# Mixing: the first decay chunk right behind the projections, the first two groups' block operand written by ScalarE, and the tokenizer's weight chunks queued behind the patches

## The edit

- Mixing, TensorE: the next turn's transposes (`front`) and the query-key product move from before the decay chunks to behind the first and the second chunk; the first chunk waits for two fewer reads of the projections' buffers.
- Mixing, ScalarE: for groups 0 and 1 it writes `att_block`, with three copies of `att` a group, each scaled by a column of a 0/1 mask that is one on the rows of one sequence. SyncE's transfers remain for groups 2 to 7.
- Tokenizer: SyncE loads the patches of the turn after next before each weight chunk, so chunk c is queued behind patches c + 2. ScalarE takes the chunk's high part between the first and the second root of the following turn; VectorE takes the low part behind the moments of z.

```diff
@@ -202,12 +202,12 @@
                     sp.dma_start(patches[:, half, :], io["patches"][2 * i + half]).then_inc(patches_loaded[half], 16)
 
             load_patches(0)
+            load_patches(1)
             with sp.Fori(0, SPLITS) as c:
-                load_patches(c + 1)
+                load_patches(c + 2)
 
                 sp.wait_ge(low_done, c + 1)
                 sp.dma_start(raw[:, :, :], io["in_proj"].rearrange("(k p) (c n) -> c p k n", p=128, n=COLS)[c]).then_inc(raw_loaded, 16)
-            load_patches(PAIRS - 1)
 
         @block.scalar
         def _(act):
@@ -247,8 +247,11 @@
             act.dma_start(norm[:, :], io["norm_w"]).then_inc(out_loaded, 16)
             act.dma_start(raw_out[:, :, :], io["out_proj"].rearrange("(m p) n -> p m n", p=128)).then_inc(out_loaded, 16)
 
-            def turn(i):
+            def turn(i, split=False):
                 std_of(i + 1, mv, std, 0)
+                if split:
+                    act.wait_ge(raw_loaded, 16 * i)
+                    act.copy(w_hi[:, :, bass.ds((i - 1) * COLS, COLS)], raw[:, :, :]).then_inc(high_done, 1)
                 std_of(i, mv2, std2, 1)
                 turned_high(i + 1)
 
@@ -256,12 +259,10 @@
             whole = SPLITS * 128 * (zeros.shape[1] // E)
             rest = to_clear[whole:].rearrange("(p s) e -> p (s e)", p=128)
             act.dma_start(rest, zeros[:, 0:rest.shape[1]]).then_inc(cleared, 16)
+            turn(0)
             with act.Fori(0, SPLITS) as i:
                 act.dma_start(to_clear[0:whole].rearrange("(c p s) e -> c p (s e)", p=128, c=SPLITS)[i], zeros[:, :]).then_inc(cleared, 16)
-                turn(i)
-                act.wait_ge(raw_loaded, 16 * i + 16)
-                act.copy(w_hi[:, :, bass.ds(i * COLS, COLS)], raw[:, :, :]).then_inc(high_done, 1)
-            turn(PAIRS - 2)
+                turn(i + 1, True)
             act.wait_ge(out_loaded, 32)
             for m in range(Z_TILES):
                 act.activation(w_out[:, m, :], raw_out[:, m, :], ACT.Copy, scale=norm[:, m:m + 1])
@@ -331,12 +332,12 @@
             def turn(i, last, split=False):
                 if not last:
                     front_normed(i + 1)
-                if split:
-                    split_low(i - 1)
                 z_moments(i, 0)
                 z_moments(i, 1)
                 if not last:
                     turned_low(i + 1, 0)
+                if split:
+                    split_low(i - 1)
                 v.wait_ge(z_std_ready, i + 1)
                 step(v.reciprocal(rstd2[:, :], std2[:, :]))
                 z_normalized(i, 0)
@@ -1354,6 +1355,7 @@
         one = sb("one", [R, 1])
         table = sb("table", [1, 1])
         mark = sb("mark", [1, 2])
+        seq_of = sb("seq_of", [R, R])
 
         index = sb("index", [R, 2, 2], U32)
         gathered = sb("gathered", [R, 2, 2, E])
@@ -1455,6 +1457,7 @@
         vals_ready = sem("vals_ready")
         block_zero = sem("block_zero")
         marked = sem("marked")
+        block_by_act = sem("block_by_act")
         block_ready = [sem(f"block_ready{p}") for p in range(2)]
         y_ps_ready = sem("y_ps_ready")
         y_read = sem("y_read")
@@ -1478,7 +1481,8 @@
                        (dtl_bias[:, :], io["dtl_bias"].partition_broadcast(R)), (dt_bias[:, :], io["dt_bias"].partition_broadcast(R)),
                        (factor[:, HEADS:DTL], io["factor"].partition_broadcast(R)), (a_log[:, :], io["a_log"].partition_broadcast(R)),
                        (out_bias[:, :], io["out_bias"].partition_broadcast(R)),
-                       (causal[:, :], io["causal"]), (odd[:, :], io["odd"])]
+                       (causal[:, :], io["causal"]), (odd[:, :], io["odd"]),
+                       (seq_of[:, :], io["block_of"])]
 
         const_casts = [(level_of[:, :, :], io["level_of"])]
         all_consts = 16 * len(const_loads)
@@ -1498,11 +1502,10 @@
 
             def spread(i, g):
 
-                if g == 0:
+                if g == 2:
                     sp.wait_ge(att_ready, DC * (i + 1) + 2)
-                if g >= 2:
-
-                    sp.wait_ge(y_ps_ready, GROUPS * i + g - 1)
+
+                sp.wait_ge(y_ps_ready, GROUPS * i + g - 1)
                 for b in range(SPT):
                     rows = slice(b * SEQ, (b + 1) * SEQ)
                     sp.dma_start(att_block[rows, g % 2, b], att[rows, g]).then_inc(block_ready[g % 2], 16)
@@ -1512,7 +1515,7 @@
 
                     sp.wait_ge(residual_ready, i + 1)
                     front_load(i + 1)
-                for g in range(GROUPS):
+                for g in range(2, GROUPS):
                     spread(i, g)
                 if not last:
                     store_levels(i + 1)
@@ -1623,6 +1626,11 @@
 
                         act.wait_ge(att_ready, DC * i + n + 1)
                     act.activation(decay[:, n % 2, 0:cols], ps_decays[n % 2][0:R, 0:cols], ACT.Exp).then_inc(decay_ready, 1)
+                act.wait_ge(att_ready, DC * (i + 1) + 2)
+                for g in range(2):
+                    for b in range(SPT):
+                        ins = act.activation(att_block[:, g, b], att[:, g], ACT.Copy, scale=seq_of[:, b * SEQ:b * SEQ + 1])
+                    ins.then_inc(block_by_act, 1)
                 if not last:
                     grow(i + 1)
                     log_grown(i + 1)
@@ -1923,7 +1931,10 @@
 
             def heads(i, g):
                 pe.wait_ge(vals_ready, GROUPS * i + g + 1)
-                pe.wait_ge(block_ready[g % 2], 16 * SPT * (GROUPS // 2 * i + g // 2 + 1))
+                if g < 2:
+                    pe.wait_ge(block_by_act, 2 * i + g + 1)
+                else:
+                    pe.wait_ge(block_ready[g % 2], 16 * SPT * ((GROUPS // 2 - 1) * i + g // 2))
                 if g >= 2:
                     pe.wait_ge(y_read, GROUPS * i + g)
                 for n in range(GROUP):
@@ -1957,6 +1968,14 @@
                                             start=(k == 0 and c == 0), stop=(k == KE - 1 and c == 2))
                 ins.then_inc(dtl_ready, 1)
 
+            def query_keys(i):
+
+                pe.wait_ge(xs_ready, CONV_TILES * i + 2)
+                pe.wait_ge(out_read, i + 1)
+                for h in range(2):
+                    ins = pe.matmul(ps_out[h][0:R, E:E + R], xs[:, 0, h * R:(h + 1) * R], xs[:, 1, h * R:(h + 1) * R], start=True, stop=True)
+                ins.then_inc(qk_ps_ready, 1)
+
             def total(i):
 
                 pe.wait_ge(decay_in_ready, i + 1)
@@ -1970,20 +1989,14 @@
                 for m in range(Z_TILES):
                     project(i, 2 + 2 * m, 2 + m)
                     project(i, 3 + 2 * m, CONV_TILES + m)
-                if not last:
-                    front(i + 1)
-
-                pe.wait_ge(xs_ready, CONV_TILES * i + 2)
-
-                pe.wait_ge(out_read, i + 1)
-                for h in range(2):
-                    ins = pe.matmul(ps_out[h][0:R, E:E + R], xs[:, 0, h * R:(h + 1) * R], xs[:, 1, h * R:(h + 1) * R], start=True, stop=True)
-                ins.then_inc(qk_ps_ready, 1)
-
-                pe.wait_ge(fm_read, FM_TILES * (i + 1) + 4)
                 pe.wait_ge(levels_loaded, 128 * i + 128)
                 for n in range(DC):
                     a, b = CHUNKS[n]
+
+                    if n == 0:
+                        pe.wait_ge(fm_read, FM_TILES * (i + 1) + 2)
+                    if n == 1:
+                        pe.wait_ge(fm_read, FM_TILES * (i + 1) + 4)
 
                     pe.wait_ge(decay_ready, DC * i + n + 1)
                     out = ps_decays[n % 2][0:R, 0:(b - a) * BOTH]
@@ -1999,8 +2012,12 @@
                                         level_rows[0:LROWS, :, 2 * m * HEADS:(2 * m + 2) * HEADS].rearrange("p c (t h) -> p t c h", h=HEADS),
                                         start=True, stop=True)
                     ins.then_inc(level_ps_ready, 1)
-                    if n == 1 and not last:
-                        project_dtl(i + 1)
+                    if n == 0 and not last:
+                        front(i + 1)
+                    if n == 1:
+                        query_keys(i)
+                        if not last:
+                            project_dtl(i + 1)
                 for g in range(GROUPS + 2):
                     if g < GROUPS:
                         turn_x(i, g)
```

## The program it belongs to

```python
# tokenizer
patches = x.reshape(...).transpose(...).reshape(64, 36, 768)
z = layernorm(patches, ln1_g, ln1_b)
z = z @ W_proj + b_proj
z = layernorm(z, ln2_g, ln2_b)
h = concat([cls_tok, concat([cls_token, z]) + pos_emb])
...
# second layer's mixing (32 heads of 64, state 128)
zxbcdtdl = hidden_states @ in_proj_w.T + in_proj_b        # z, xBC, dt, dl
xBC = silu(causal 4-tap convolution of xBC)               # x, Bm, Cm
dt = softplus(dt + dt_bias); v = x * dt
g = -exp(A_log) * dt; lam = softplus(L * dl)
gc = cumsum(g)
decay = exp(where(causal, gc[t] - gc[s], -inf))           # per head, t x s
qk = einsum('btgn,bsgn->bgts', Cm, Bm)
att = qk * decay * lam_ts                                 # lam_ts: lam at the level of (t, s)
y = einsum('bhts,bshp->bthp', att, v) + x * D
y = rmsnorm(y * silu(z)) * norm_w
out = y @ out_proj_w.T + out_proj_b
```

## The kernel as it stood

| | before |
|---|---|
| median of the runs | 2054.22 us |
| the profiled execution | 2057.21 us, span 2055.5 us |
| TensorE busy (PE) | 1694.8 us, 82% |
| VectorE busy (DVE) | 1350.4 us, 66% |
| ScalarE busy (ACT) | 795.7 us, 39% |
| GpSimd busy (POOL) | 452.2 us, 22% |
| block operand transfers (`mx_att_block`) | 264 issues of 45.1 KB |

### Profiler output for the unedited kernel

One profiled execution on the slowest core, in us unless ns is written; L12 is line 12 of the kernel. 1 busy time (PEld: TensorE's weight loads), 2 busy tenths in 40 slices (PEclk: granted clock), 3 DMA queues, 4 the chain that ended last, 5 costly groups with the idle time before them and its releaser, 6 DMA issues. The chain is left out here.

```text
span 2055.5 us, 37720 instructions
## 1 busy us (share of the span) xinstructions
PE 1694.8 (82%) x11654; PEld 1467.6 (71%) x11654; DVE 1350.4 (66%) x3606; ACT 795.7 (39%) x2078; POOL 452.2 (22%) x611
## 2 busy tenths in 40 slices
PE   5777856999993798988988989889887539997999
PEld 3555746999992686776767867668675438886998
DVE  4664565666653677867867867677764457765687
ACT  1223325544532543635626536355361233331111
POOL 1221023343421120210202202012000225542333
PEclk8787856999996797998988978879888559998999
DMA  5440122342211120110211201112011413332222
GB/s 164 174 157 5 52 90 100 97 131 87 90 43 42 34 52 19 39 45 28 43 31 35 51 19 39 38 29 49 25 24 38 148 32 105 113 106 58 63 71 65
DMA packets 125445, 135.04 MB, mean 66 GB/s; under 512 B 56496, under 2 KB 106200, under 8 KB 124180
## 3 DMA queue, kind: packets, MB, share of 16 engines
q1 hardware_dynamic: 91036, 62.11, 11.0%
q0 software_dynamic: 23168, 51.22, 8.6%
q10 hardware_dynamic: 11170, 20.85, 2.8%
HBM read 81.70 MB, written 40.18 MB: 59 GB/s over the span
## 5 line engine op out<-in xcount | busy, mean ns | idle before, releaser
L1756 DVE SCALAR_TENSOR_TENSOR mx_xs<-mx_padded,mx_taps,mx_xs 128x228 f32<-128x228 f32 x594 | 233.4, 448 | 20.3 <-ACT mx_xs L1612 17.6
L1932 PE MATMUL mx_ps_fm<-mx_att_block,mx_vals 114*64 114x114 f32 x1408 | 166.1, 391 | 57.8 <-DMA mx_att_block<-mx_att 57.8
L1272 PE MATMUL x_ps_up<-x_rowsT_hi,x_up_hi 128*128 128x256 f32 (+1 forms) x668 | 195.3, 292 | 10.8 <-issue 5.7
L1272 PE MATMUL x_ps_up<-x_rowsT_lo,x_up_hi 128*128 128x256 f32 (+1 forms) x668 | 190.7, 286 | 0.0
L1272 PE MATMUL x_ps_up<-x_rowsT_hi,x_up_lo 128*128 128x256 f32 (+1 forms) x668 | 190.3, 285 | 0.0
L1932 PEld LDWEIGHTS mx_ps_fm<-mx_att_block,mx_vals 114*64 114x64 f32 x1408 | 115.4, 160 | 93.3 <-DMA mx_att_block<-mx_att 50.7
L1941 PE MATMUL mx_ps_out<-w_out,mx_zs 128*114 128x256 f32 x704 | 176.2, 394 | 3.8 <-DVE mx_zs L1830 3.8
L1631 ACT ACTIVATE mx_y<-mx_zs 128x456 f32<-128x456 f32 x88 | 51.5, 585 | 330.1 <-DVE mx_zs L1830 330.1
L1552 POOL TENSOR_TENSOR mx_mark<-mx_mark 1x1 f32<-1x1 f32 x11 | 2.7, 242 | 726.7 <-DVE mx_index L1652 640.9
L1941 PEld LDWEIGHTS mx_ps_out<-w_out,mx_zs 128*114 128x114 f32 x704 | 119.2, 179 | 56.6 <-issue 27.8
L1283 PE MATMUL x_ps_down<-x_down_hi,x_inner_hi 128*128 128x256 f32 (+1 forms) x518 | 153.0, 295 | 4.5 <-DVE x_inner_lo L1226 2.8
(11 more groups left out here) (337 smaller groups left out, 4882.4 us busy)
## 6 DMA issues: line engine op xcount, KB each, us to landing
expert_rows<-x_result SPq DMA_DIRECT2D x48, 256.0 KB, 2.3
mx_att_block<-mx_att SPq DMA_DIRECT2D x264, 45.1 KB
expert_rows<-tk_zeros ACTq DMA_DIRECT2D x9, 1024.0 KB
tk_patches<-in_patches SPq DMA_DIRECT2D x22, 342.0 KB
x_up_raw<-in_w_in POOLq DMA_DIRECT2D x7, 1024.0 KB
x_down_raw<-in_w_out POOLq DMA_DIRECT2D x7, 1024.0 KB
normed_rows<-r_normed_half SPq DMA_DIRECT2D x22, 228.0 KB
lam_rows<-mx_level_parts SPq DMA_DIRECT2D x22, 228.0 KB
```

The costliest lines, as they stand in the source:

```text
L1272: ins = pe.matmul(out, wt[p][:, u, k, m * 128:m * 128 + w], xt[:, k, :], start=(k == 0 and c == 0), stop=(k == KE - 1 and c == 2))
L1756: v.scalar_tensor_tensor(dst, padded[:, n % RING, :, c:c + SEQ], taps[:, n, c:c + 1], dst, ALU.mult, ALU.add).then_inc(conv_step if c < TA ...
L1932: ins = pe.matmul(ps_fm[g % 2][low * HD:(low + 1) * HD, m * G2 + h * R:m * G2 + (h + 1) * R], vals[:, g % 2, h, n, :], att_block[:, g % 2, ...
```

## On the chip

Change in run time: -4.0%.

The change took the kernel from 2057.05 us to 1975.43 us (medians of four runs each, 2053.1 to 2060.42 before and 1971.09 to 1979.99 after; a fourth run of the kernel before, 2059.87 us, moved its median from 2054.22 us). The ratio is 0.9604, 95% interval 0.9572 to 0.9636, some 81 us. The profiled execution took 1979.99 us, its span 1978.3 us.

The account below looks back on a forecast made before the run. The prediction took TensorE's 57.8 us wait for block-operand transfers in mixing and VectorE's 52.2 us wait for patches in the tokenizer as the limits. Savings of 46 and 14 us, together 60 off 2054, gave 1994 us, range 1968 to 2028.

Parts of the forecast that it names:

- ScalarE's copies of the block operand: Mixing: three copies each replace the first two groups' transfers, starting the first group near 956.2; 4.2 us a turn, 46 us.
- the tokenizer: Patches issued ahead of the weight chunk: 20 us over nine turns, taken as 14 because ScalarE waits for a later chunk.
- the earlier decay chunk: Mixing, TensorE: counted as nothing, since its Exp had no idle time in front; ScalarE was still at Silu and table load.
- The price: Mixing, ScalarE: three copies of 304 elements a row take under 1.8 us, judged from the 512-element Exp's 0.60 us.
- A rival: Mixing: the lost 4.7 us wait had slowed what followed; new order alone stays within 5 us; no chance given.
- The feared loss: Mixing: the wait only moves to the third group's transfers, while the tokenizer's later chunk holds ScalarE: 2052 us; no change 0.05.

## Review

### Why the prediction was right in its main term and wrong in another

**The total.** The forecast was 1994 us, with a range of 1968 to 2028; 1975.4 us were measured. Three terms had been added up to 60 us: ScalarE's copies of the block operand for 46 us, the tokenizer for 14 us, and the earlier decay chunk for nothing. Each part was then run alone against the kernel before on one chip: the copies took 47 us off (ratio 0.9772), TensorE's new order 25 us (0.9879), the tokenizer 11.5 us (0.9944). That is 83 us against 81 us for the whole. So two terms were right in kind and nearly in size, and 25 us came from a term that had been put at nothing. The time lay in the range because the range reached 26 us below the forecast, not because these 25 us had been foreseen; in that respect it was luck.

**The main cause** is that the wait for the transfers that wrote the block operand is gone. TensorE had stood 57.8 us in all ahead of the block operand's matmuls; with ScalarE writing the first two groups it stood 10.7 us, and the first group started 2.18 us behind the last product instead of 5.86 us. The price was right too: three copies took about 1.4 us, forecast under 1.8, and the values of VectorE, not the copies, then set the start, as forecast. With the copies alone the kernel was 47 us faster.

**The step that failed** was to count the earlier decay chunk as nothing because the first Exp had no idle time in front of it. That reading was right, and it still holds after: the Exp starts at 918.09, right behind the table load of 916.79. But moving the chunk ahead of the transposes does something else. It fills a 1.78 us pause in which TensorE waited for the next turn's normalised rows. In six of the nine turns before that follow the first, the granted clock fell from 1.00 to 0.50 in or right behind that pause. Then the decay chunks, which otherwise keep pace with VectorE, were held up by TensorE: in one such turn the third Exp waited 4.47 us for TensorE, where in a turn at full clock it waited 1.53 us for VectorE. Those six turns took 81.8 to 86.5 us, and the three in which the clock stayed up until the last chunks took 80.6 us. The forecast was worked out from a turn of 80.6 us, as if all were so. The new order alone took 25 us off, with eight of nine turns at 80.6 to 80.9 us. That it is the pause, and not the chunk's earlier place, was shown by leaving the old order and filling the pause with matmuls whose result nothing reads: turns of 81.3 us throughout, and 15 us off the whole, though the filler took 3.29 us in a pause of 1.78. Why the same pause brought the clock down in some turns and not in others stays open.

**A rival fell.** The extra gain could have come from the lost wait of 4.7 us ahead of the first group, if that wait had slowed what followed it. But with the copies alone, which take this wait away and leave the pause, turns of 76.5 us still alternated with turns of 78.9 and 80.2 us at a mean clock of 0.89 and 0.87.

**The tokenizer** was forecast a little too high: 14 us against 10 to 11.5. The gain came by the mechanism that was forecast: with the patches loaded ahead of the weight chunk, VectorE's wait for patches went from 52.2 to 19.2 us, 33 us where 20 had been counted. The loss came from elsewhere. The forecast had taken 6 us off because ScalarE would wait for a later chunk, but ScalarE's wait for chunks was 5.1 us before and 4.1 us after. What took most of the gain back was VectorE's wait for TensorE's projection, 7.8 us before and 31.5 us after. So the transfers had hidden a second limit close behind them, and that the two errors nearly cancelled was luck.

**The feared loss did not come.** The other side was that the third group's transfers, still tied to the first group's matmuls, would become the wait. They were issued at 931.06, as the first group ended, and the third group began at 936.65 without waiting, since TensorE had the second group and an output projection to do in between. All waits for those transfers came to 1.3 us in the whole profile.

Between the tokenizer and the first mixing turn 2.5 us were given back (10.2 us ahead became 7.7). The mixing stage has one more constant to load there, but the traces don't show that it is the reason: from the second stage's first transposes to the first mixing turn it took 479.5 to 481.6 us in the four kernels without that constant, and 481.1 and 482.2 us in the two with it.

### What to carry to other kernels

When a loop's turns do the same work, list the length and the granted clock of all of them before a single turn is read as typical: a spread of 80.6 to 86.5 us with the clock falling from 0.92 to 0.82 is a cost in itself, and a cost that no wait in the short turn shows. A pause of TensorE that lies off the critical path can still be worth filling, with work that is due anyway, when the clock falls behind it and the next stretch then depends on TensorE at half clock. And small block transfers whose start depends on the last product of a chain can be cheaper as masked copies on an engine that stands idle there: here 1.4 us on ScalarE in place of transfers whose consumer started 5.86 us after that product.

### What the runs showed of the hardware that was not expected

TensorE's clock fell to its lower level (0.50 granted, 1.2 GHz) in turns whose longest stops ahead of the fall were 1.15 us in the projections and 1.78 us ahead of the transposes, with dense matmuls between them at 1.00 (2.4 GHz); in other turns of the same program the same two stops left it at 1.00 until the last decay chunks. So the same code cost 80.6 us in one turn and 86.5 us in another. With the copies alone and with the tokenizer's part alone the kinds of turn came in a fixed round of three (79.0, 80.2 and 76.6 us; 84.5, 80.6 and 80.7 us). Where the second of these stops was filled or moved, the clock never fell that early in 27 turns. The Trainium skill, on the page "TensorE: Matmul & The Clock Gate", in Part 1 on the clock gate, under "What's actually happening", says that the throttled state is the default, that activity releases it, and that there are two levels. The trace agrees as to the levels: 1.00 at 1271 us and 0.50 at 1273 us in the turn shown. The cost is not only TensorE's own busy time (77.40 us against 69.93 us a turn) but where it lands: the decay chunks run as a relay of three engines, and in the long turn the third Exp waited 4.47 us for TensorE instead of 1.53 us for VectorE.
